# Row statistics of the latents taken inside the feed-forward, and their two normalisations as one reciprocal root

## The chip, the cores and the metric

The kernel runs on one core of a Trainium2 chip. The metric is device time in microseconds (us). Three runs of the kernel before took 1409.85, 1411.18 and 1411.53 us; the median, 1411.18, is the time before.

## The reference, cut to what matters

The kernel computes two layers of gated cross-attention with feed-forwards on x of 32 sequences x 128 rows x 128 columns, with a context of 77 rows a sequence. The change concerns the step between the first layer's feed-forward and the second layer's attention: x is updated by the feed-forward, and then normalised twice in a row, once by the outer function and once by the attention itself (in the reference, x there is called "latents").

```python
def _layernorm(x, axis=-1, eps=1e-05):
    m = jnp.mean(x, axis=axis, keepdims=True)
    v = jnp.var(x, axis=axis, keepdims=True)
    return (x - m) / jnp.sqrt(v + eps)
...
def layer_norm(x, gamma, beta):            # inside _L1_xattn_ref
    mu = jnp.mean(x, axis=-1, keepdims=True)
    var = jnp.var(x, axis=-1, keepdims=True)
    return (x - mu) * jax.lax.rsqrt(var + EPS) * gamma + beta
...
x = x + jnp.tanh(g_ffn[0]) * _L0_ffn_ref(_layernorm(x, axis=-1), ...)
x = x + jnp.tanh(g_xattn[1]) * _L1_xattn_ref(ctx_1024, _layernorm(x, axis=-1), ...)
```

With a row's variance v, the first normalisation multiplies by r = 1/sqrt(v + eps), which leaves a variance of v*r*r, and the second multiplies by 1/sqrt(v*r*r + eps). Their product is 1/sqrt(v + eps*(v + eps)), that is 1/sqrt(v*(1 + eps) + eps*eps).

## The kernel before, in words

All of x lies in SBUF as `w.X` (128 rows on the partitions, 32 sequences, 128 columns). The program is a chain of stages, each a block in which the five engines run their own instruction lists and meet at its end: `setup`, `split0`, `project0`, `attention0`, `feed_forward0`, `split1`, `attention1`, `split2`, `mixture`. Within a block the order on every engine is the order in which the Python code emits the instructions, and semaphores tie the engines together.

`feed_forward0` works on chunks of four sequences (k counts 8 chunks, c the four bodies of a chunk, n = 4k + c the sequences). A body on PE (L893 and above) turns one sequence's hidden values back to rows (`to_rows`, L885), runs nine convolution products for a later tile (`convolve`, L876) and projects an earlier sequence (`project`, L893). ACT takes tanh and a biased copy of each convolution tile (L935, L936) and a scaled, rounded copy of the turned rows (L944). POOL takes the rounding bias off (L831) and quantises the next chunks' input (L817, L823). SP turns the integers by DMA. DVE's list in a body c is:

1. `residual` of the sequence three bodies back (L1011): adds the projection to `w.X`. PE's next `project` waits for it, since there is one bank for projections.
2. In body 2: `rows_low` (L989).
3. `scale_of` (L1000 to L1005): the largest value of a row, its step and its reciprocal.
4. `multiply` (L993): the silu of a convolution tile, once ACT is done with it.
5. In bodies 0 and 1: `normalise`, two sequences of three chunks ahead (L973); in body 2: `scales_of` (L979 to L985). Chunks 5 to 7 have nothing ahead to normalise.

`split1` (the function `split_transposed`) normalises and transposes the context ("ctx" job) and then x ("x" job) into fp16 pairs in `kv`. PE, ACT and POOL take all eight groups of ctx before the first of x. ctx is normalised by POOL with factors that exist already; x is normalised by DVE (L416). Before x, DVE runs `latent_scale`: 32 statistics (`bn_stats`, L60), 32 aggregations (`bn_aggr`, L63), a reciprocal root by three Newton steps (L48 to L54, 12 operations), two products (L1083, L1084), a second root (12) and a last product (L1086). DVE's `normalise` waits on the semaphore `turned` of the x job; PE gives the first two signals at L441, ahead of its own x groups:

```python
for job in jobs:                        # PE's list in split_transposed
    ...
    pe.sem_inc(job.turned, 2)           # L441
    chunks(pe, job, turn)
```

After the x job, DVE runs `mask_keys` (L1061 to L1069), and `attention1` begins.

Of the kernel before, what the change touches and what calls it, by code (L numbers as in the profile page):

```python
# [9 lines left out]
ALU = mybir.AluOpType  # L10
# [3 lines left out]
B, S, D = 32, 128, 128  # L14
# [14 lines left out]
EPS = 1e-5  # L29
# [11 lines left out]
def late(x, least=1):  # L41

    return not isinstance(x, int) or x >= least


def rsqrt(dve, link, out, var, t1, t2):

    link(dve.tensor_scalar(t1, var, EPS, None, ALU.add))  # L48
    link(dve.tensor_single_scalar(t2.bitcast(INT32), t1.bitcast(INT32), 1, ALU.arith_shift_right))
    link(dve.tensor_scalar(out.bitcast(INT32), t2.bitcast(INT32), -1.0, float(0x5F3759DF), ALU.mult, ALU.add))  # L50
    for _ in range(3):
        link(dve.scalar_tensor_tensor(t2, out, -0.5, out, ALU.mult, ALU.mult))
        link(dve.tensor_tensor(t2, t2, t1, ALU.mult))
        link(dve.scalar_tensor_tensor(out, t2, 1.5, out, ALU.add, ALU.mult))  # L54


def row_statistics(dve, link, w, bn):

    for b in range(B):
        last = dve.bn_stats(bn[:, b], w.X[:, b])  # L60
    link(last)
    for b in range(B):
        last = dve.bn_aggr(w.mv[:, b], bn[:, b])  # L63
    link(last)


def linker(eng, sem, base=0):


    n = [0]  # L70

    def link(ins):
        n[0] += 1
        ins.then_inc(sem, 1)
        eng.wait_ge(sem, base + n[0])
    return link
# [692 lines left out]
def feed_forward0(nc, w, bank):  # L769
# [3 lines left out]
    with Memory(nc, "feed_forward0") as m:  # L773
# [5 lines left out]
        biased = m.sb("biased", [S, 2, HID])  # L779
        whole, ints = m.sb("whole", [S, CH, HID], FP16), m.sb("ints", [128, CH, M0, S], FP16)  # L780
        amax2, step2, scale2, out_of = m.sb("amax2", [S, 1]), m.sb("step2", [S, 1]), m.sb("scale2", [S, 2]), m.sb("out_of", [S, CH])
        t1, t2 = m.sb("t1", [S, B]), m.sb("t2", [S, B])
        (rsqrt_done, normed_in, scales, rounded_in, quant, turned, rows_hi, rows_lo, conved, activated, silued, returned,
         scale_in, biased_in, whole_in, projected, added, chain, achain, out_scale_in) = (
            m.sem(n) for n in ("rsqrt_done", "normed_in", "scales", "rounded_in", "quant", "turned", "rows_hi", "rows_lo",
# [9 lines left out]
        def chunks(body):  # L795
            for k in range(NCH):
                body(k, k % 2)

        def within(k, ahead):

            return not isinstance(k, int) or k + ahead < NCH

        def next_tile(k, u, c):

            return (within(k, 1), k + 1, 1 - u, c + 1) if c < CH - 1 else (within(k, 2), k + 2, u, 0)

        def behind(k, c, lag):

            first = isinstance(k, int) and k * CH + c < lag
            return (not first, k * CH + (c - lag), (c - lag) % CH, k if c >= lag else k - 1)  # L810
# [111 lines left out]
        def _(act):  # L922
# [24 lines left out]
            def body(k, u):  # L947
                for c in range(CH):
                    quantise(k, c)
                    more, chunk, _, t = next_tile(k, u, c)  # L950
                    if more:
                        activate(chunk, t)
                    if c == 1 and within(k, 2):
                        rows_high(k + 2, u)
# [8 lines left out]
        @block.vector  # L963
        def _(dve):
            LINKS = 2
            OUT_LINKS = 2

            def normalise(k, u, half):
                if half == 0 and late(k, 2):
                    dve.wait_ge(turned, k - 1)  # L970
                for c in range(2 * half, 2 * half + 2):
                    one = slice(k * CH + c, k * CH + c + 1)
                    last = dve.tensor_scalar(normed[:, u, c:c + 1], w.X[:, one, :], w.mv[:, one, 0:1], w.rstd[:, one],  # L973
                                             ALU.subtract, ALU.mult)
                last.then_inc(normed_in, 1)

            def scales_of(k, u):
                dve.wait_ge(normed_in, 2 * k + 2)
                dve.tensor_reduce(amax[:, u], normed[:, u], AX.X, ALU.max, apply_absolute_value=True).then_inc(chain, 1)  # L979
                dve.wait_ge(chain, k * LINKS + 1)  # L980
                if late(k, 2):
                    dve.wait_ge(quant, k - 1)
                dve.tensor_scalar(step_of[:, u], amax[:, u], 1e-5, 1.0 / 127.0, ALU.max, ALU.mult).then_inc(chain, 1)
                dve.wait_ge(chain, k * LINKS + 2)
                dve.reciprocal(scale[:, u], step_of[:, u]).then_inc(scales, 1)  # L985

            def rows_low(k, u):
                dve.wait_ge(rows_hi, k + 1)
                dve.tensor_tensor(rows_l[:, u], rows_t, rows_h[:, u], ALU.subtract).then_inc(rows_lo, 1)  # L989

            def multiply(k, u, t):
                dve.wait_ge(activated, k * M0 + (t + 1))
                dve.scalar_tensor_tensor(silu[:, u, t], tanh[:, t % 2], 1.0, pre[:, t % 2], ALU.add, ALU.mult).then_inc(silued, 1)  # L993

            def scale_of(k, c):
                n = k * CH + c
                dve.wait_ge(returned, n + 1)
                if not isinstance(k, int) or n >= 2:
                    dve.wait_ge(biased_in, n - 1)
                dve.tensor_reduce(amax2[:], bank[3 + c % 2][:, :], AX.X, ALU.max, apply_absolute_value=True).then_inc(achain, 1)  # L1000
                dve.wait_ge(achain, n * OUT_LINKS + 1)
                dve.tensor_scalar(step2[:], amax2[:], 2e-5, 1.0 / 127.0, ALU.max, ALU.mult).then_inc(achain, 1)
                dve.wait_ge(achain, n * OUT_LINKS + 2)
                dve.reciprocal(scale2[:, c % 2:c % 2 + 1], step2[:]).then_inc(scale_in, 1)
                dve.tensor_tensor(out_of[:, c:c + 1], step2[:], w.ffn_out[:], ALU.mult).then_inc(out_scale_in, 1)  # L1005

            def residual(n, c):
                row = w.X[:, n:n + 1, :]
                dve.wait_ge(projected, n + 1)
                dve.wait_ge(out_scale_in, n + 1)  # L1010
                dve.scalar_tensor_tensor(row, out_p.unsqueeze(1), out_of[:, c:c + 1], row, ALU.mult, ALU.add).then_inc(added, 1)  # L1011

            def body(k, u):
                for c in range(CH):
                    there, n, at, _ = behind(k, c, 3)
                    if there:
                        residual(n, at)
                    if c == 2 and within(k, 2):
                        rows_low(k + 2, u)
                    if c < CH - 1:  # L1020
                        scale_of(k, c + 1)
                    if c == CH - 1 and within(k, 1):
                        scale_of(k + 1, 0)
                    more, *tile = next_tile(k, u, c)
                    if more:
                        multiply(*tile)
                    if c < 2 and within(k, 3):
                        normalise(k + 3, 1 - u, c)
                    if c == 2 and within(k, 3):
                        scales_of(k + 3, 1 - u)  # L1030

            rsqrt(dve, linker(dve, rsqrt_done), w.rstd[:], w.mv[:, :, 1], t1[:], t2[:])
            for k in range(3):
                if k == 2:
                    rows_low(0, 0)
                    rows_low(1, 1)
                for half in range(2):
                    normalise(k, k % 2, half)
                scales_of(k, k % 2)
            for t in range(M0):  # L1040
                multiply(0, 0, t)
            multiply(1, 1, 0)
            scale_of(0, 0)
            chunks(body)
            for n in range(B - 3, B):
                residual(n, n % CH)


def mask_keys(w, kv, jobs):
# [24 lines left out]
def latent_scale(w):  # L1074

    def memory(m):
        t1, t2, r, v = (m.sb(n, [S, B]) for n in ("t1", "t2", "r", "v"))
        bn = m.sb("bn", [S, B, 6])

        def work(dve, link):  # L1080
            row_statistics(dve, link, w, bn)
            rsqrt(dve, link, r[:], w.mv[:, :, 1], t1[:], t2[:])
            link(dve.tensor_tensor(v[:], r[:], r[:], ALU.mult))  # L1083
            link(dve.tensor_tensor(v[:], v[:], w.mv[:, :, 1], ALU.mult))  # L1084
            rsqrt(dve, link, w.rstd[:], v[:], t1[:], t2[:])
            link(dve.tensor_tensor(w.rstd[:], w.rstd[:], r[:], ALU.mult))  # L1086
        return work
    return memory

# [815 lines left out]
```

## Time and profile before

| what | value |
|---|---|
| time before, median of three | 1411.18 us |
| profiled execution, its own time | 1409.91 us |
| its span | 1407.9 us |
| PE, PEld busy | 1186.7 us (84%), 889.4 us (63%) |
| DVE, ACT, POOL busy | 1085.4 us (77%), 931.6 us (66%), 903.1 us (64%) |
| mean granted clock of TensorE | 0.887 of full speed |

The busy shares are means over stages with different limits; no engine is busy all the time. The times below are microseconds from the start of the span. In the order of time each row has its start, its duration, the engine, the line and the operation, output<-input tiles and shapes, how many (xN), and in brackets the engine's idle time ahead of it with what ended it. PE means matmuls, PEld weight loads, PEq PE's sequencer.

### The profile page before, as it was taken

How to read it: one execution, taken by the hardware profiler on the slowest of the kernel's cores; microseconds unless marked ns; L12 is line 12 of the kernel's file. 1: busy time of each engine (PE TensorE's matmuls, PEld its weight loads, DVE VectorE, ACT ScalarE, POOL GpSimd, SP SyncE). 2: the span in 40 equal slices, each digit the busy share in tenths (PEclk: the TensorE clock that was granted, in tenths of full speed). 3: DMA queues.
4: the chain of work that ended last, by engine and by line, in shares of the span. 5: the costliest groups of instructions: out<-in, count | busy, mean ns of one | idle time of the engine just before them, and what ended most of it. 6: DMA issues, size and time to landing. Idle time of an engine off the chain costs nothing. (4 is left out here: it accounts for less than half of the span.)

```text
span 1407.9 us, 39161 instructions
## 1 busy us (share of the span) xinstructions
PE 1186.7 (84%) x14613; PEld 889.4 (63%) x14613; DVE 1085.4 (77%) x2846; ACT 931.6 (66%) x1858; POOL 903.1 (64%) x855
## 2 busy tenths in 40 slices
PE   1578999949874699999999999999994688888887
PEld 1445777734542488888887878787873355555555
DVE  5888888867868666767767676868675799998996
ACT  0668999936655488787887878787872455454554
POOL 0250999945767366676666666666663477777778
PEclk9669555559995799999999999999997799999999
DMA  9100000001220011111111211112111000000000
GB/s 228 55 1 1 13 16 16 16 10 27 42 53 1 1 32 32 32 32 32 25 32 32 32 25 32 32 32 30 31 29 23 1 2 9 8 7 7 7 8 16
DMA packets 121437, 37.30 MB, mean 26 GB/s; under 512 B 105876, under 2 KB 119612, under 8 KB 121276
## 3 DMA queue, kind: packets, MB, share of 16 engines
q1 hardware_dynamic: 110235, 31.70, 10.8%
q10 hardware_dynamic: 11040, 3.42, 1.0%
q8 instruction: 106, 1.74, 0.5%
q14 instruction: 56, 0.45, 0.1%
HBM read 9.92 MB, written 2.10 MB: 9 GB/s over the span
## 5 line engine op out<-in xcount | busy, mean ns | idle before, releaser
L1178 POOL TENSOR_TENSOR attention_pl_l<-attention_probs_l,attention_ph_l 128x512 f16<-128x512 f32 x128 | 148.4, 1159 | 180.3 <-ACT attention_ph_l L1348 180.3
L1412 DVE TENSOR_REDUCE attention_negmax<-bank 128x2 f16<-128x410 f32 x256 | 137.7, 579 | 136.3 <-PE bank L1257 136.0
L1594 POOL TENSOR_TENSOR mixture_hidden_l<-mixture_hidden,mixture_hidden_h 128x512 f16<-128x512 f32 x128 | 148.4, 1160 | 74.8 <-ACT mixture_hidden_h L1681 74.8
L612 POOL TENSOR_TENSOR attention_probs_l<-attention_probs,attention_probs_h 77x512 f16<-77x512 f32 x128 | 145.5, 1153 | 52.7 <-ACT attention_probs_h L694 48.5
L1178 POOL TENSOR_TENSOR attention_pl_c<-attention_probs_c,attention_ph_c 77x512 f16<-77x512 f32 x128 | 147.8, 1155 | 0.0
L1690 ACT ACTIVATE mixture_tanh<-bank 128x512 f32<-128x512 f32 x128 | 76.4, 597 | 105.3 <-PE bank L1641 105.3
L1639 PE MATMUL bank<-mixture_xs,moeh 128*128 128x512 f16 x256 | 98.2, 383 | 32.0 <-DVE mixture_hidden L1772 32.0
L1272 PEld LDWEIGHTS bank<-identh,attention_negmax 128*128 128x128 f16 (+1 forms) x1024 | 83.3, 107 | 55.7
L1240 PE MATMUL bank<-layer_kv,ah 128*128 128x128 f16 x1024 | 108.7, 220 | 11.1 <-PEq L89 11.0
L1348 ACT ACTIVATE attention_probs_l<-bank 128x512 f32<-128x512 f32 x128 | 76.4, 597 | 56.8 <-PE bank L1272 56.8
L1268 PE MATMUL bank<-attention_th,layer_kv 128*128 128x512 f16 (+1 forms) x256 | 97.0, 379 | 14.7 <-issue 14.5
L1240 PE MATMUL bank<-v1h,layer_kv 128*128 128x256 f16 (+1 forms) x512 | 105.9, 274 | 1.3 <-DVE attention_vl_c L1419 1.3
L1406 DVE SCALAR_TENSOR_TENSOR attention_tl<-bank,attention_th 128x512 f16<-128x512 f32 x128 | 87.8, 686 | 17.8 <-ACT attention_th L1339 17.8
L1764 DVE SCALAR_TENSOR_TENSOR mixture_half<-mixture_tanh,bank 128x512 f32<-128x512 f32 x128 | 87.3, 682 | 15.6 <-ACT mixture_tanh L1690 15.4
L1272 PE MATMUL bank<-identh,attention_negmax 128*128 128x128 f16 (+1 forms) x1024 | 98.9, 219 | 0.0
L1640 PE MATMUL bank<-mixture_xs,moel 128*128 128x512 f16 x256 | 97.7, 381 | 0.0
L1641 PE MATMUL bank<-mixture_xs,moeh 128*128 128x512 f16 x256 | 97.5, 381 | 0.0
L1286 PE MATMUL bank<-attention_vh_l,attention_ph_l 128*128 128x65 f16 x512 | 95.4, 194 | 2.0 <-POOL attention_pl_c L1178 2.0
L1270 PE MATMUL bank<-attention_tl,layer_kv 128*128 128x512 f16 (+1 forms) x256 | 97.0, 379 | 0.0
L1269 PE MATMUL bank<-attention_th,layer_kv 128*128 128x512 f16 (+1 forms) x256 | 97.0, 379 | 0.0
L1286 PE MATMUL bank<-attention_vh_c,attention_ph_c 77*128 77x65 f16 x512 | 95.7, 195 | 0.0
L1286 PE MATMUL bank<-attention_vl_l,attention_ph_l 128*128 128x65 f16 x512 | 95.6, 192 | 0.0
(323 smaller groups left out, 4788.0 us busy)
## 6 DMA issues: line engine op xcount, KB each, us to landing
X<-in_x SPq DMA_DIRECT2D x4, 512.0 KB, 9.2
out<-X SPq DMA_DIRECT2D x8, 256.0 KB, 2.3
attention_turned_h<-attention_heads_h SPq DMA_TRANSPOSE x96, 2.3
attention_turned_l<-attention_heads_l SPq DMA_TRANSPOSE x96, 2.3
ctx<-in_ctx SPq DMA_DIRECT2D x1, 1232.0 KB
setup_nat_w<-in_w SPq DMA_DIRECT2D x1, 1024.0 KB, 14.6
setup_nat_f<-in_fw ACTq DMA_DIRECT2D x2, 256.0 KB, 6.9
setup_nat_q<-in_q ACTq DMA_DIRECT2D x1, 512.0 KB, 8.3
```

The source lines that it names most:

```text
L612: pool.tensor_tensor(probs_l[:, n % SLOTS], probs[:, n % 2], probs_h[:, n % SLOTS], ALU.subtract).then_inc(p_split, 1)
L1178: last = pool.tensor_tensor(low[:, g % 2], whole[:, g % 2], high[:, g % 2], ALU.subtract)
L1240: last = pe.matmul(dst, x, y, start=i == 0, stop=i == 2)
L1268: pe.matmul(dst, kh, th[:, g], start=True, stop=False)
L1269: pe.matmul(dst, kl, th[:, g], start=False, stop=False)
L1272: last = pe.matmul(dst[:, h], negmax[:, g, h:h + 1].broadcast_to([S, width]), w.identh[:], start=False, stop=h == HG - 1)
L1286: last = pe.matmul(mix[:, h], x, y, start=i == 0, stop=i == len(products) - 1)
L1412: last = dve.tensor_reduce(negmax[:, g, 2 * i:2 * i + 2], score[i], AX.X, ALU.max, negate=True)
L1594: pool.tensor_tensor(hidden_l[:, e % 4, j], hidden[:, e % 2, j], hidden_h[:, e % 4, j], ALU.subtract).then_inc(hid_lo, 1)
L1639: pe.matmul(dst, wh, xs[:, u, 0], start=True, stop=False)
L1640: pe.matmul(dst, wl, xs[:, u, 0], start=False, stop=False)
L1641: last = pe.matmul(dst, wh, xs[:, u, 1], start=False, stop=True)
```

## The change

The helper `row_statistics` goes. In `feed_forward0`, DVE takes the statistics of a sequence in the same body as its residual, behind the silu and ahead of `normalise` or `scales_of`, and aggregates them one body later, behind the next residual. The last sequence's pair stands at the end of the block. In `latent_scale`, one scaling and one reciprocal root remain (the root's helper adds eps itself, so that its argument is v*(1 + eps) + eps*eps).

```diff
-def row_statistics(dve, link, w, bn):
-    for b in range(B):
-        last = dve.bn_stats(bn[:, b], w.X[:, b])
-    link(last)
-    for b in range(B):
-        last = dve.bn_aggr(w.mv[:, b], bn[:, b])
-    link(last)
...
+            def statistics(n):
+                dve.wait_ge(added, n + 1)
+                dve.bn_stats(bn[:, n % 2], w.X[:, n]).then_inc(bn_done, 1)
+
+            def aggregate(n):
+                dve.wait_ge(bn_done, n + 1)
+                dve.bn_aggr(w.mv[:, n], bn[:, n % 2])
+
             def body(k, u):
                 for c in range(CH):
                     there, n, at, _ = behind(k, c, 3)
                     if there:
                         residual(n, at)
+                    if there and n:
+                        aggregate(n - 1)
...
                     if more:
                         multiply(*tile)
+                    if there:
+                        statistics(n)
                     if c < 2 and within(k, 3):
                         normalise(k + 3, 1 - u, c)
...
             for n in range(B - 3, B):
                 residual(n, n % CH)
+                aggregate(n - 1)
+                statistics(n)
+            aggregate(B - 1)
...
         def work(dve, link):
-            row_statistics(dve, link, w, bn)
-            rsqrt(dve, link, r[:], w.mv[:, :, 1], t1[:], t2[:])
-            link(dve.tensor_tensor(v[:], r[:], r[:], ALU.mult))
-            link(dve.tensor_tensor(v[:], v[:], w.mv[:, :, 1], ALU.mult))
+            link(dve.tensor_scalar(v[:], w.mv[:, :, 1], 1.0 + EPS, EPS * EPS - EPS, ALU.mult, ALU.add))
             rsqrt(dve, link, w.rstd[:], v[:], t1[:], t2[:])
-            link(dve.tensor_tensor(w.rstd[:], w.rstd[:], r[:], ALU.mult))
```

## Rows read from the trace of the kernel before

**Rows 1.** The page's first line: the span.

```profile
span 1407.9 us, 39161 instructions
```

**Rows 2.** Windows, steady feed-forward: stretch, length, busy us by engine, clock, DMA share, GB/s.

```profile
320.00:400.00 80.00, 72.40 (x446) 40.43 (x444) 63.54 (x184) 51.82 (x84) 51.70 (x67) 1.00 0.19 37
```

**Rows 3.** Order of time from the last residual to x's first normalisation.

```profile
422.69 0.35 DVE L1011 SCALAR_TENSOR_TENSOR X<-bank,feed_forward_out_of,X 128x128 f32<-128x128 f32 x1 [1.19 <-PE bank L893]
423.36 6.29 DVE L60 BATCH_NORM_STATS2 split_bn<-X 128x6 f32<-128x128 f32 x32 [0.32 <-PEq L89]
...
429.68 2.22 DVE L63 BATCH_NORM_AGGREGATE mv<-split_bn 128x2 f32<-128x6 f32 x32
...
441.50 0.19 DVE L1086 TENSOR_TENSOR rstd<-rstd,split_r 128x32 f32<-128x32 f32 x1
...
442.34 0.78 PE L438 MATMUL bank<-ident,split_normed_ctx 77*128 77x77 f32 x4 [1.72 <-POOL split_normed_ctx L416]
442.70 3.75 DVE L416 TENSOR_SCALAR split_normed_x<-X,mv,rstd 128x128 f32 x12 [1.00 <-PEq L441]
```

**Rows 4.** Order of time, three of PE's eight ctx groups.

```profile
429.92 0.77 PE L438 MATMUL bank<-ident,split_normed_ctx 77*128 77x77 f32 x4 [2.03 <-POOL split_normed_ctx L416]
...
432.37 0.77 PE L438 MATMUL bank<-ident,split_normed_ctx 77*128 77x77 f32 x4 [1.67 <-POOL split_normed_ctx L416]
...
434.87 0.78 PE L438 MATMUL bank<-ident,split_normed_ctx 77*128 77x77 f32 x4 [1.73 <-POOL split_normed_ctx L416]
```

**Rows 5.** Order of time, end of the first attention and DVE's first row after it.

```profile
300.97 0.35 DVE L733 SCALAR_TENSOR_TENSOR X<-bank,tg,X 128x128 f32<-128x128 f32 x1 [2.14 <-PE bank L667]
...
302.17 0.18 DVE L48 TENSOR_SCALAR feed_forward_t<-mv 128x32 f32<-128x32 f32 x1 [0.30 <-PEq L89]
```

**Rows 6.** Line 60, the statistics: durations min/median/max in ns.

```profile
L60 DVE BATCH_NORM_STATS2 split_bn<-X x32: 274/276/295, 423.4 to 429.4; 128x6 f32<-128x128 f32 x32
```

**Rows 7.** Order of time, one steady chunk of the feed-forward.

```profile
361.74 0.69 ACT L944 ACTIVATE feed_forward_biased<-bank,feed_forward_scale 128x512 f32<-128x512 f32 x1
...
362.51 1.49 POOL L831 TENSOR_SCALAR feed_forward_whole<-feed_forward_biased 128x512 f16<-128x512 f32 x1 [1.56 <-ACT feed_forward_biased L944]
...
363.51 0.35 DVE L1011 SCALAR_TENSOR_TENSOR X<-bank,feed_forward_out_of,X 128x128 f32<-128x128 f32 x1
...
364.00 0.38 PE L893 MATMUL bank<-w2t,feed_forward_ints 128*128 128x128 f16 x4 [0.71 <-DVE X L1011]
...
367.96 0.69 ACT L944 ACTIVATE feed_forward_biased<-bank,feed_forward_scale 128x512 f32<-128x512 f32 x1
...
368.72 0.80 DVE L973 TENSOR_SCALAR feed_forward_normed<-X,mv,rstd 128x128 f32<-128x128 f32 x1
368.83 1.49 POOL L831 TENSOR_SCALAR feed_forward_whole<-feed_forward_biased 128x512 f16<-128x512 f32 x1
369.44 0.33 DVE L973 TENSOR_SCALAR feed_forward_normed<-X,mv,rstd 128x128 f32<-128x128 f32 x1
369.70 0.34 DVE L1011 SCALAR_TENSOR_TENSOR X<-bank,feed_forward_out_of,X 128x128 f32<-128x128 f32 x1
...
370.19 0.38 PE L893 MATMUL bank<-w2t,feed_forward_ints 128*128 128x128 f16 x4 [0.80 <-DVE X L1011]
```

**Rows 8.** Order of time, two residuals and projections of the last bodies.

```profile
394.40 0.35 DVE L1011 SCALAR_TENSOR_TENSOR X<-bank,feed_forward_out_of,X 128x128 f32<-128x128 f32 x1
...
394.90 0.39 PE L893 MATMUL bank<-w2t,feed_forward_ints 128*128 128x128 f16 x4
...
405.41 0.34 DVE L1011 SCALAR_TENSOR_TENSOR X<-bank,feed_forward_out_of,X 128x128 f32<-128x128 f32 x1
...
405.92 0.39 PE L893 MATMUL bank<-w2t,feed_forward_ints 128*128 128x128 f16 x4
```

**Rows 9.** Order of time, a two-input POOL operation and a DVE normalisation in `split1`.

```profile
448.44 1.14 POOL L467 TENSOR_TENSOR layer_kv<-split_whole_x,layer_kv 128x512 f32 x1 [0.43 <-ACT layer_kv L455]
448.52 1.15 DVE L416 TENSOR_SCALAR split_normed_x<-X,mv,rstd 128x128 f32 x1
```

More of the change, by code:

```diff
@@ L781, in feed_forward0 @@
         amax2, step2, scale2, out_of = m.sb("amax2", [S, 1]), m.sb("step2", [S, 1]), m.sb("scale2", [S, 2]), m.sb("out_of", [S, CH])
-        t1, t2 = m.sb("t1", [S, B]), m.sb("t2", [S, B])
+        t1, t2, bn, bn_done = m.sb("t1", [S, B]), m.sb("t2", [S, B]), m.sb("bn", [S, 2, 6]), m.sem("bn_done")
         (rsqrt_done, normed_in, scales, rounded_in, quant, turned, rows_hi, rows_lo, conved, activated, silued, returned,
@@ L1076, in memory @@
     def memory(m):
-        t1, t2, r, v = (m.sb(n, [S, B]) for n in ("t1", "t2", "r", "v"))
-        bn = m.sb("bn", [S, B, 6])
+        t1, t2, v = (m.sb(n, [S, B]) for n in ("t1", "t2", "v"))
         def work(dve, link):
-            row_statistics(dve, link, w, bn)
-            rsqrt(dve, link, r[:], w.mv[:, :, 1], t1[:], t2[:])
-            link(dve.tensor_tensor(v[:], r[:], r[:], ALU.mult))
-            link(dve.tensor_tensor(v[:], v[:], w.mv[:, :, 1], ALU.mult))
+            link(dve.tensor_scalar(v[:], w.mv[:, :, 1], 1.0 + EPS, EPS * EPS - EPS, ALU.mult, ALU.add))
             rsqrt(dve, link, w.rstd[:], v[:], t1[:], t2[:])
-            link(dve.tensor_tensor(w.rstd[:], w.rstd[:], r[:], ALU.mult))
         return work
```

## The prediction

> **What bounds the kernel now.** I read the busy time by stretches first, then the order of time around the end of the feed-forward, then one steady chunk of the feed-forward and its last bodies. The kernel is one chain of stages with a barrier between them; the change touches two neighbours, `feed_forward0` (302 to 423 us) and `split1` (from 423 us). In the steady feed-forward, PE is busy 72.40 of 80.00 us and DVE 63.54 [rows 2]: PE leads, but DVE has little to spare, so the question is whether DVE work added there falls into gaps.
>
> At the end of the feed-forward the last residual starts on DVE at 422.69, and 0.67 us later DVE begins `split1` with 32 statistics (6.29 us, so 0.20 each), 32 aggregations (2.22, 0.07 each) and a chain of dependent small operations whose last starts at 441.50 and takes 0.19 [rows 3]. That is 18.33 us of DVE time, and the change takes most of it away. But the next row of DVE is the one to read: the first normalisation of x starts at 442.70 after an idle 1.00 us, and what ended the wait is PE's sequencer at line 441, not DVE itself [rows 3]. Line 441 is `pe.sem_inc(job.turned, 2)`; PE reaches it for the x job only after all eight groups of the ctx job, the last of which starts at 442.34 [rows 3]. The ctx job runs PE, ACT and POOL and needs nothing of DVE. So the DVE chain lies beside the ctx job and was ready 1.00 us before it was wanted.
>
> **The change part by part.**
>
> *What leaves split1.* From 431.90 to 441.69 DVE ran 27 dependent operations, 0.36 us each; 13 are left (one scaling, twelve of the root), an estimate of 4.7 us, so DVE would be ready at about 428 in place of 441.69. It then waits for PE's signal as now, only longer. Worth of the 13.6 us taken away: 0. What hid them is the ctx job; what is late next is that same job.
>
> One side effect is possible. PE's ctx groups start at 429.92, 432.37 and 434.87 [rows 4]: 2.45 us apart while DVE aggregates, 2.50 while DVE runs the root. With the root over early, later groups may run at 2.45. Five groups by 0.05 would be 0.25; as the shorter root now falls on the first groups, I take -0.15, with bounds 0 and -0.5.
>
> *What enters the feed-forward: its end.* The last residual is followed by a statistic that waits for it, and an aggregation that waits for that; the aggregation of the row before fits into the first wait. The first attention ends in the same three operations: there the residual starts at 300.97 and the next stage's first DVE row at 302.17, 1.20 us later [rows 5], against 0.67 now [rows 3]. DVE's last row holds the barrier, so +0.53, with nothing beside it to cover it. Bounds 0.4 and 0.6.
>
> *The steady chunks.* Each row gets a statistic behind its silu (0.20) and an aggregation behind its residual (0.07), 8.6 us in all. POOL doesn't stretch a statistic: 274 to 295 ns over the 32 that ran beside POOL [rows 6]. Neither added wait stops DVE inside the loop: the residual that a statistic waits for is over a whole `scale_of` earlier, the statistic that an aggregation waits for a body earlier.
>
> In a chunk of 12.8 us PE stands still twice, each time before a projection that waits for DVE's residual: at 364.00 (0.71 idle, residual from 363.51) and at 370.19 (0.80 idle, residual from 369.70) [rows 7]; 0.49 from a residual's start to its projection. The first residual stands behind `scales_of`, the second behind two normalisations. One statistic is now ahead of each. Aggregations follow the residuals, and are swallowed by DVE's waits for ACT later in the body.
>
> First stall: the residual of 363.51 moves by 0.20, and the projection, the convolution after it and ACT with it. Second stall: the silu waits for ACT (+0.20) and has its own statistic behind it (+0.20), so the first normalisation would start at 369.12 in place of 368.72. But that normalisation took 0.80 us, and the next one 0.33 [rows 7]: it was held by POOL, whose operation started at 368.83, and the second one started 0.61 after POOL did. DVE's lateness is absorbed as long as POOL's operation starts when it did. That operation needs ACT's result of 367.96, ready at 368.65; POOL follows ACT by 0.08 (ACT 361.74 + 0.69, POOL 362.51) [rows 7]. ACT 0.20 later gives 368.93 for POOL, +0.10, and the second normalisation and the residual move by this 0.10. So a cycle pays 0.10 of its 0.40. Three cycles have both statistics (the second stalls of chunks 2 to 4), +0.30; the first stall of chunk 4 has no POOL hold behind it, +0.20. Together +0.50 (chunks and rows are counted from 0). Bounds: 0 if POOL hides all, 4 x 0.40 = 1.6 if nothing.
>
> *The last bodies, which normalise nothing ahead.* PE runs without a gap there, yet by a hair: residual 394.40 and projection 394.90, residual 405.41 and projection 405.92 [rows 8], 0.50 and 0.51 where 0.49 is the least. A statistic of 0.20 ahead pushes such a projection by 0.18; this reaches the silu of the body after next through convolution and ACT, so every other of the 7 bodies from 394 to 411 adds 0.18: 3.5 x 0.18 = +0.63. Bounds 0 and 7 x 0.20 = 1.4.
>
> *Sum.* -0.15 + 0.53 + 0.50 + 0.63 = +1.5 us. The profiled execution took 1409.91 us (span 1407.9 [rows 1]), so 1411.4; the median of the three runs shown is 1.27 above it, so 1412.7 us.
>
> **A rule weighed.** In the trace, POOL's one-input operation of 368.83 lasts 1.49 us, but a normalisation of DVE ran within it in 0.33 from 369.44 [rows 7]; POOL's two-input operation at 448.44 (1.14 us) held a normalisation begun 0.08 after it for 1.15, to its end [rows 9]. The Trainium skill ("SBUF — State Buffer", Who interferes with whom) has the port pair that the two engines share as an exclusive lock for the whole instruction, whoever starts first, against such DVE operations in a two-port mode. The trace agrees at 448.44 and not at 368.83. By this rule the change would be slower, as in rival 1.
>
> **The rivals.**
>
> 1. *Held to POOL's end (slower).* Now the normalisation starts 0.11 ahead of POOL's operation; after the change 0.19 behind it (369.12 against 368.93). If a DVE operation that comes second is held to the end, as at 448.52, it starts at 368.93 + 1.49 = 370.42, and the residual follows two normalisations of 0.26 later, at 370.94 in place of 369.80: 1.14 a cycle, three cycles 3.4, in all +4.9: 1416.1. It decides from the point at which the statistic moves the normalisation past POOL's start. For: rows 9. Against: the 0.33 of rows 7 inside the same POOL operation.
> 2. *No cover in the loop (slower or same).* 1.6 + 1.4 + 0.53 - 0.15 = +3.4, 1414.6; since 2.8 us is the edge of what can be told, a part of it counts as no change. Against: the 0.80 of the held normalisation.
> 3. *All covered in the loop.* +0.53 - 0.15 = +0.4, 1411.6. For: PE's gaps are stalls that POOL also causes. Against: the hair of 0.01 to 0.02 in rows 8.
> 4. *The shorter chain counts (faster).* If x's normalisation could start when DVE is ready, 13.6 us would go, less the 1.65 above: about 1399. Against it is the releaser of the 442.70 row; only a reading of that row that is wrong would allow it. A milder form, ctx groups all quicker by 0.05 and loop free, still ends near no change.
>
> **How the numbers follow.** A measurement of this kernel can tell about 0.2%, 2.8 us. Forecast 48 in 100, rival 1 12, rival 2 13, rival 3 20, rival 4 7. Faster: rival 4, 0.07. Slower: rival 1, 8 of rival 2's 13, 3 of the forecast's 48: 0.23. The rest 0.70. Range 1409.6 to 1416.5: the low end is rival 3 less 2 us for the scatter of runs (1409.85 to 1411.53 shown), the high end takes in rivals 1 and 2; rival 4 and a little more stay out.
>
> **What would show it.** In the order of time, x's first normalisation should follow the barrier at the same distance as now (442.70 - 423.36 = 19.3 us), with DVE idle some 14 us before it, ended by PE's sequencer at the same statement; a distance several us shorter makes my main step wrong. The first DVE row of `split1` should be about 1.65 us later than 423.36, with 1.2 us from the last residual to it. In the chunks, the held normalisation should take under 0.80, and residual to residual 12.8 to 13.0 us; 14 would mean rival 1. The projections near 394 and 405 should show a short wait for X.

## The result, and the profile after

The changed kernel took 1413.47 us (median of 16 runs, 1411.92 to 1414.39), the kernel before 1409.65 us beside it (16 runs, 1408.62 to 1411.53): a ratio of 1.0025, 95% interval 1.0017 to 1.0033. A second comparison gave 1.0024 (1.0013 to 1.0035). So the change makes the kernel slower by some 3.5 us, more than the 2.8 us that the prediction took as the least that can be told; the forecast was +1.5.

The page after, first lines, against [rows 1]: DVE is less busy than before (1085.4 us), and the span is 3.1 us longer.

```profile
span 1411.0 us, 39147 instructions
## 1 busy us (share of the span) xinstructions
PE 1186.4 (84%) x14613; PEld 888.9 (63%) x14613; DVE 1080.3 (77%) x2832; ACT 930.2 (66%) x1858; POOL 901.2 (64%) x855
```

The same window of the steady feed-forward as [rows 2] shows where: DVE went from 63.54 to 68.28 us busy, PE from 72.40 to 70.05. PE gets through less of its work in 80 us.

```profile
320.00:400.00 80.00, 70.05 (x432) 39.23 (x431) 68.28 (x217) 49.65 (x81) 50.98 (x67) 1.00 0.19 37
```

The order of time around the end of the stage, against [rows 3]. Three things are to be seen. From the last residual (425.23) to the next stage's first DVE row (426.44) it is 1.21 us, 0.67 before. DVE's root is over soon after; then DVE waits 16.13 us, still ended by PE's sequencer (line 441 is line 431 here). And x's first normalisation stands 19.08 us behind the stage's first DVE row, 19.34 before.

```profile
425.23 0.35 DVE L1001 SCALAR_TENSOR_TENSOR X<-bank,feed_forward_out_of,X 128x128 f32<-128x128 f32 x1 [0.91 <-PE bank L883]
425.50 0.17 DVE L1009 BATCH_NORM_AGGREGATE mv<-feed_forward_bn 128x2 f32<-128x6 f32 x1
425.62 0.29 DVE L1005 BATCH_NORM_STATS2 feed_forward_bn<-X 128x6 f32<-128x128 f32 x1
425.95 0.18 DVE L1009 BATCH_NORM_AGGREGATE mv<-feed_forward_bn 128x2 f32<-128x6 f32 x1
426.44 0.18 DVE L1085 TENSOR_SCALAR split_v<-mv 128x32 f32<-128x32 f32 x1 [0.30 <-PEq L79]
...
445.52 0.64 DVE L406 TENSOR_SCALAR split_normed_x<-X,mv,rstd 128x128 f32 x2 [16.13 <-PEq L431]
```

PE's ctx groups, against [rows 4], are now 2.43 us apart:

```profile
433.01 0.78 PE L428 MATMUL bank<-ident,split_normed_ctx 77*128 77x77 f32 x4 [1.99 <-POOL split_normed_ctx L406]
435.44 0.78 PE L428 MATMUL bank<-ident,split_normed_ctx 77*128 77x77 f32 x4 [1.66 <-POOL split_normed_ctx L406]
```

A steady chunk, against [rows 7]. The row to look for is the 0.62 of `step_of` at 377.10: four elements a partition, 0.17 before. The projection behind it waits 1.36 us in place of 0.71. The held normalisation (383.26) takes 0.51 in place of 0.80.

```profile
370.55 0.34 DVE L1001 SCALAR_TENSOR_TENSOR X<-bank,feed_forward_out_of,X 128x128 f32<-128x128 f32 x1
...
376.21 1.49 POOL L821 TENSOR_SCALAR feed_forward_whole<-feed_forward_biased 128x512 f16<-128x512 f32 x1 [1.56 <-ACT feed_forward_biased L934]
377.10 0.62 DVE L973 TENSOR_SCALAR feed_forward_step_of<-feed_forward_amax 128x4 f32<-128x4 f32 x1
377.85 0.35 DVE L1001 SCALAR_TENSOR_TENSOR X<-bank,feed_forward_out_of,X 128x128 f32<-128x128 f32 x1
378.34 0.38 PE L883 MATMUL bank<-w2t,feed_forward_ints 128*128 128x128 f16 x4 [1.36 <-DVE X L1001]
...
383.08 1.49 POOL L821 TENSOR_SCALAR feed_forward_whole<-feed_forward_biased 128x512 f16<-128x512 f32 x1 [0.26 <-ACT feed_forward_biased L934]
383.26 0.51 DVE L963 TENSOR_SCALAR feed_forward_normed<-X,mv,rstd 128x128 f32<-128x128 f32 x1
383.69 0.33 DVE L963 TENSOR_SCALAR feed_forward_normed<-X,mv,rstd 128x128 f32<-128x128 f32 x1
383.95 0.34 DVE L1001 SCALAR_TENSOR_TENSOR X<-bank,feed_forward_out_of,X 128x128 f32<-128x128 f32 x1
384.43 0.38 PE L883 MATMUL bank<-w2t,feed_forward_ints 128*128 128x128 f16 x4 [0.71 <-DVE X L1001]
```

From residual to residual this is a first stretch (over `scales_of`) of 377.85 - 370.55 = 7.30 us and a second (over the held normalisation) of 383.95 - 377.85 = 6.10; before they were 6.65 and 6.19. A chunk takes 13.39 in place of 12.84.

The sum by stages, from the profiles: first to last residual of the feed-forward 87.68 us (84.87 before, +2.8), end of the stage +0.5, ctx job -0.25, all ahead of the first residual -0.3 and all behind x's first normalisation +0.3. That is the 3.1 us of the span.

### The profile page after: what moved, and what is told of

Its sections match the earlier page's. It is cut to its first block and busy times, and to the rows that moved or that the text cites. A ratio compares the mean times of both kernels' runs of the same rounds, so it can differ in the third digit from the quotient of the medians.

```text
span 1411.0 us, 39147 instructions
## 1 busy us (share of the span) xinstructions
PE 1186.4 (84%) x14613; PEld 888.9 (63%) x14613; DVE 1080.3 (77%) x2832; ACT 930.2 (66%) x1858; POOL 901.2 (64%) x855
```

## The experiments

Theory 1: the excess over the forecast is a hold. Ahead of `scales_of`, the statistic moves `step_of` to a moment at which POOL's operation keeps it out. Theory 2, the rival: it is DVE's load as such, wherever the 8.6 us stand. Beside this, the main step of the prediction (the chain in `split1` is worth nothing, because the ctx job covers it) had to be tried alone.

The lengths in this table are from DVE's residual rows of each profile (us): first and second stretch and chunk as above, and the first to the last residual. Ratio and interval are against the kernel before, run beside it.

| kernel | first, second stretch, chunk | first to last residual | ratio, interval |
|---|---|---|---|
| before | 6.65, 6.19, 12.84 | 84.87 | 1 |
| changed | 7.30, 6.10, 13.39 | 87.68 | 1.0025 (1.0017 to 1.0033) |
| changed, again | 7.30, 6.10, 13.40 | 87.22 | 1.0024 (1.0013 to 1.0035) |
| one root alone | 6.65, 6.19, 12.85 | 84.86 | 1.0006 (0.9997 to 1.0015) |
| statistic behind | 6.82, 6.35, 13.17 | 86.25 | 1.0017 (1.0008 to 1.0026) |
| statistic ahead of the silu | 6.65, 6.10, 12.75 | 84.69 | 1.0003 (0.9994 to 1.0012) |
| statistic twice | 7.17, 6.14, 13.31 | 88.64 | 1.0026 (1.0017 to 1.0035) |
| step in two-input form | 6.84, 6.10, 12.94 | 85.83 | 1.0012 (1.0003 to 1.0021) |
| ahead of the silu, jobs in turns | 6.65, 6.10, 12.75 | 84.64 | 0.9960 (0.9947 to 0.9974) |
| before, jobs in turns | 6.65, 6.17, 12.82 | 84.78 | 1.0034 (1.0021 to 1.0046) |

**One root alone.**

```diff
             row_statistics(dve, link, w, bn)
-            rsqrt(dve, link, r[:], w.mv[:, :, 1], t1[:], t2[:])
-            link(dve.tensor_tensor(v[:], r[:], r[:], ALU.mult))
-            link(dve.tensor_tensor(v[:], v[:], w.mv[:, :, 1], ALU.mult))
+            link(dve.tensor_scalar(v[:], w.mv[:, :, 1], 1.0 + EPS, EPS * EPS - EPS, ALU.mult, ALU.add))
             rsqrt(dve, link, w.rstd[:], v[:], t1[:], t2[:])
-            link(dve.tensor_tensor(w.rstd[:], w.rstd[:], r[:], ALU.mult))
```

> Only the single root of the change; the 64 statistics stay in split1. My theory: DVE's chain in split1 lies beside the ctx job, so 14 operations less (27 to 13, about 4.9 us of DVE at 0.36) move nothing: time of the kernel before within 0.3 us, x's first normalisation still about 19.3 us behind the stage's first statistic, DVE idle before it about 6 us in place of 1.00, ended by PE's sequencer. Rival (the chain counts): 4.9 us faster. A small side effect, ctx groups 2.45 in place of 2.50 us apart once DVE is done, may give 0.1 us.

No change can be told, and DVE's idle time ahead of x grew from 1.00 to 5.88 us, ended as before by PE's sequencer. The 4.9 us went into waiting; the rival falls.

```profile
435.99 0.19 DVE L54 SCALAR_TENSOR_TENSOR rstd<-split_t,rstd 128x32 f32<-128x32 f32 x1
442.06 1.15 DVE L416 TENSOR_SCALAR split_normed_x<-X,mv,rstd 128x128 f32 x4 [5.88 <-PEq L441]
```

**The statistic behind `normalise` and `scales_of`.**

```diff
                     if more:
                         multiply(*tile)
-                    if there:
-                        statistics(n)
                     if c < 2 and within(k, 3):
                         normalise(k + 3, 1 - u, c)
                     if c == 2 and within(k, 3):
                         scales_of(k + 3, 1 - u)
+                    if there:
+                        statistics(n)
```

> The changed kernel with each statistic moved behind normalise or scales_of, so still ahead of the next residual. Theory 1 (a hold by POOL): in the changed kernel the statistic moves the step_of operation from 0.70 to 0.89 us behind the start of POOL's operation, where POOL holds it 0.45 us; four chunks lose 0.45 each. Behind scales_of the statistic can't do this: step_of back to 0.17 us (0.62 in the changed kernel), first stall to second stall's projections 6.66 + 0.20 = 6.86 us (7.30 changed, 6.66 before), chunk 13.1 us (13.39 changed, 12.84 before), total about 1.1 us under the changed kernel. Theory 2 (DVE's load as such): the place in the body does not matter, chunk 13.4 and the time of the changed kernel.

The first stretch is 6.82 and `step_of` never over 0.18 us; the span is 1.2 us under the changed kernel's (1409.8 against 1411.0). With the same count of DVE operations, theory 2 would have left all that alone. (The two ratios, 1.0017 and 1.0025, have intervals that overlap; it is the rows that decide.) The second stretch grew to 6.35, since the statistic now stands behind the hold and can't be swallowed by it. The two tile rows of `step_of` (minimum, median and maximum in ns), of the changed kernel and then of this one:

```profile
L973 DVE TENSOR_SCALAR feed_forward_step_of<-feed_forward_amax x8: 169/398/623, 306.7 to 390.5; 128x4 f32<-128x4 f32 x8
```

```profile
L973 DVE TENSOR_SCALAR feed_forward_step_of<-feed_forward_amax x8: 169/170/182, 306.3 to 389.1; 128x4 f32<-128x4 f32 x8
```

**The statistic ahead of the silu.**

```diff
+                    if there:
+                        statistics(n)
                     more, *tile = next_tile(k, u, c)
                     if more:
                         multiply(*tile)
-                    if there:
-                        statistics(n)
```

> The changed kernel with each statistic moved ahead of the silu, where DVE waits for ACT 0.64 and 1.05 us in the two bodies that matter. Theory 1: neither residual nor step_of is late any more, chunk 12.84 to 12.9 us, first to last residual 84.9 to 85.2 us (84.87 before, 87.68 changed); what stays is 0.54 at the end of the stage less 0.26 in the ctx job: total +0.3 us against the kernel before, about 2.8 under the changed one. Theory 2: same DVE work in the loop, so chunk 13.4 and the time of the changed kernel.

The loop's cost is gone: 84.69 us from first to last residual, and the kernel can't be told from the one before. DVE waits for ACT at that place, and the statistic fits into the wait: behind it the silu still waits 0.58 us, where it waited 1.05 in the kernel before. The chunk is even 0.09 shorter than before; why was not tried.

```profile
366.04 0.29 DVE L1005 BATCH_NORM_STATS2 feed_forward_bn<-X 128x6 f32<-128x128 f32 x1
366.90 0.69 DVE L983 SCALAR_TENSOR_TENSOR feed_forward_silu<-feed_forward_tanh,feed_forward_pre 128x512 f32<-128x512 f32 x1 [0.58 <-ACT feed_forward_pre L926]
```

**The statistic twice.**

```diff
+            def spare(n):
+                dve.wait_ge(added, n + 1)
+                dve.bn_stats(bn_spare[:, n % 2], w.X[:, n])
...
                     if there:
+                        spare(n)
                         statistics(n)
```

The tile `bn_spare` is not read.

> The changed kernel with every statistic of the loop taken twice (the second result is not used): 0.20 us of DVE more ahead of each residual. Theory 1: the hold ends when POOL lets go, so the first stall's stretch stays at 7.30 us and step_of takes about 0.42 in place of 0.62; the held normalisation takes 0.20 less as well; chunk 13.4 to 13.5 us; the bodies that normalise nothing add some 0.5, the end of the stage 0.2: total +0.7 to +1.2 us against the changed kernel. Theory 2: chunk 13.8 us, total +2.3 us or more against the changed kernel.

A part of theory 1 fell here. I had taken the hold to end at a fixed moment, so that a later `step_of` would wait less. It did not wait at all:

```profile
376.95 1.49 POOL L822 TENSOR_SCALAR feed_forward_whole<-feed_forward_biased 128x512 f16<-128x512 f32 x1 [1.96 <-ACT feed_forward_biased L935]
```

```profile
377.77 0.17 DVE L974 TENSOR_SCALAR feed_forward_step_of<-feed_forward_amax 128x4 f32<-128x4 f32 x1
```

The reason is to be seen in the first of these rows: POOL's operation started later as well, and `step_of` came 0.82 us behind it, not 1.09. The three places known by then are 0.70 (before: free), 0.82 (here: free) and 0.89 (changed: held for 0.45). So the first stretch has no hold, and doubling the statistics made the chunk shorter than the changed kernel's. (7.17 is 6.65 + 0.52, where two statistics would be 0.40; where the rest comes from was not looked into.) From first to last residual it is +0.96 us against the changed kernel, but 0.88 of that stands behind the nineteenth residual, in bodies that normalise nothing, where some 0.5 was expected; and the total, for which 0.7 to 1.2 was expected, can't be told from the changed kernel's by the ratios. So theory 1 is not confirmed by this run. Theory 2, which wanted a chunk of 13.8, falls.

**`step_of` in another form.** One instruction is changed, and a constant tile set once:

```diff
-                dve.tensor_scalar(step_of[:, u], amax[:, u], 1e-5, 1.0 / 127.0, ALU.max, ALU.mult).then_inc(chain, 1)
+                dve.scalar_tensor_tensor(step_of[:, u], amax[:, u], 1e-5, part127[:], ALU.max, ALU.mult).then_inc(chain, 1)
...
+            dve.memset(part127[:], 1.0 / 127.0)
```

> The changed kernel with one instruction of scales_of in another form: step_of as scalar_tensor_tensor with a small constant tile as second input, in place of tensor_scalar. Everything else stays, so DVE's count of operations does too. Theory 1 (POOL holds this form of DVE operation from between 0.82 and 0.89 to about 1.3 us behind the start of its own): the two-input form is not held there; step_of takes 0.15 to 0.2 us in place of 0.62, the first stall's stretch 6.8 to 6.9 us (7.30 changed, 6.65 before), chunk 13.0 to 13.2 us, total 0.9 to 1.8 us under the changed kernel. Theory 2 (any DVE operation that lands there is held, or it is the load): step_of 0.62 and the changed kernel's time.

At the same place, 0.89 us behind POOL's start, the two-input form took 0.16 us:

```profile
373.22 1.49 POOL L822 TENSOR_SCALAR feed_forward_whole<-feed_forward_biased 128x512 f16<-128x512 f32 x1 [1.56 <-ACT feed_forward_biased L935]
```

```profile
374.11 0.16 DVE L974 SCALAR_TENSOR_TENSOR feed_forward_step_of<-feed_forward_amax,feed_forward_part 128x4 f32<-128x4 f32 x1
```

The first stretch is 6.84, that is 6.65 and one statistic; the median was 1410.10 us, the changed kernel's 1411.74 in the same comparison. The order of operations is the same, so these 1.6 us are what the hold costs, as far as medians whose intervals overlap can say; from first to last residual it is 87.68 less 85.83, 1.85 us, where four holds of 0.45 are 1.8. (The chunk, 12.94, came out just under the range given. It is 0.10 above the kernel before, which is what the prediction worked out for a cycle.)

**The changed kernel again**, without an edit.

> The changed kernel once more, beside the others on the same chip: the 0.25% over the kernel before again, chunk 13.39 us, step_of 0.62 us in four chunks.

The ratio repeated. The hold was there in three chunks of this profile, not four (the first of them has 6.84 and 0.17). From first to last residual this profile has 87.22 us, 0.46 less than the other one of the same kernel: one hold less, 0.45. In the chunk without the hold `step_of` came 0.89 us behind POOL's start, as in the others, but passed, and POOL's operation took 1.52 us in place of 1.49. The two rows, of POOL and of DVE:

```profile
348.24 1.52 POOL L821 TENSOR_SCALAR feed_forward_whole<-feed_forward_biased 128x512 f16<-128x512 f32 x1 [1.56 <-ACT feed_forward_biased L934]
```

```profile
349.13 0.17 DVE L973 TENSOR_SCALAR feed_forward_step_of<-feed_forward_amax 128x4 f32<-128x4 f32 x1
```

All eight `step_of` of this profile:

```profile
L973 DVE TENSOR_SCALAR feed_forward_step_of<-feed_forward_amax x8: 169/176/623, 305.6 to 388.9; 128x4 f32<-128x4 f32 x8
```

**Taking the cover away.** In `split_transposed`, the loops of PE, ACT and POOL are turned inside out for `split1`, so that ctx and x groups come in turns, with the first signals of both jobs ahead of the loop (PE's part is shown):

```diff
+        def take_turns(eng, what):
+            if together:
+                for k in range(NCH):
+                    for job in jobs:
+                        getattr(job, what)(k, k % 2)
...
                 pe.sem_inc(job.turned, 2)
-                chunks(pe, job, turn)
+            take_turns(pe, "turn")
```

It was run with the statistic ahead of the silu, and with the kernel before.

> The changed kernel with the statistic ahead of the silu, and in split1 PE, ACT and POOL take the ctx and x groups in turns in place of all ctx first. Theory (cover): DVE is ready 3 us behind the barrier now, but the ctx job's order hides that; with the groups in turns x's first normalisation starts within 4 us of the stage's first DVE row (19.1 in the changed kernel), POOL's 1.73 + 0.75 + 1.13 = 3.61 us a pair sets the pace, some 31 us from the barrier to POOL's last subtraction in place of 39: total 4 to 8 us under the kernel before (the low end if POOL's two-input subtractions and DVE's normalisations hold each other up). Rival (split1 is bound by the sum of the two jobs on one engine whatever the order): no gain.

> The kernel before, without the change, with the same turns in split1: the price of the DVE chain once its cover is gone. Theory (cover): the first x group waits for DVE's 18.3 us and everything queued behind it on PE, ACT and POOL waits too; then POOL's 3.61 us a pair for about seven pairs: total 5 to 10 us over the kernel before, and 12 to 16 us over the changed kernel with the same turns. Rival: the chain is cheap even then, both within 3 us of each other.

With the change, x's first normalisation starts 3.45 us behind the stage's first DVE row (422.27), released by DVE's own root, and POOL's last subtraction ends at 453.93, 31.7 us behind that row (39.2 before). The kernel took 1402.75 us, where the kernel before took 1408.47 and the changed kernel 1411.74 beside it.

```profile
422.27 0.18 DVE L1097 TENSOR_SCALAR split_v<-mv 128x32 f32<-128x32 f32 x1 [0.30 <-PEq L79]
...
425.72 0.39 DVE L415 TENSOR_SCALAR split_normed_x<-X,mv,rstd 128x128 f32 x1 [0.48 <-DVE rstd L54]
```

```profile
452.81 1.12 POOL L468 TENSOR_TENSOR layer_kv<-split_whole_x,layer_kv 128x512 f16<-128x512 f32 x1
```

Without the change, the same turns lose: x starts 15.06 us behind the first DVE row (421.44), and POOL stands still for 12.49 us ahead of its first subtraction for x.

```profile
421.44 0.29 DVE L60 BATCH_NORM_STATS2 split_bn<-X 128x6 f32<-128x128 f32 x1 [0.32 <-PEq L89]
...
436.50 2.31 DVE L425 TENSOR_SCALAR split_normed_x<-X,mv,rstd 128x128 f32 x8 [0.48 <-DVE rstd L1098]
```

```profile
440.40 1.13 POOL L478 TENSOR_TENSOR layer_kv<-split_whole_x,layer_kv 128x512 f16<-128x512 f32 x1 [12.49 <-ACT layer_kv L465]
```

That median is 1412.88, 10.1 us over the other. This is the price of the chain without cover. I expected 12 to 16, and 5 to 10 over the kernel before (it was 4.4). POOL stood still beside the dependent operations, and they took 6.0 us (430.01 to 436.02), not the 9.8 of the kernel before, where four of them took 1.09 to 1.13 us each beside POOL, this one the first:

```profile
431.93 1.13 DVE L48 TENSOR_SCALAR split_t<-mv 128x32 f32<-128x32 f32 x1
```

## Why the prediction was right, and where not

The measured 1413.47 is 0.8 us from the forecast of 1412.7, and that is luck: two misses of opposite sign, +1.5 and -2.3, nearly cancel. The forecast stood on 1411.18 as the time before, and the kernel before was at 1409.65 in that comparison; the change cost 3.8 us by the medians where 1.5 was forecast, and it fell on the side that had 23 in 100. The sign given for the chunks, 12.8 to 13.0 us from residual to residual, was missed too: it was 13.39.

*What leaves split1: right.* Nothing was gained, at the same statement as the row of [rows 3] said, and the one-root run shows it alone. The side effect on the ctx job was -0.25, forecast -0.15: the groups run at 2.43 once DVE is still. (The 13 operations that stay took 2.96 us, where the prediction estimated 4.7 from 0.36 each, the mean beside POOL; with DVE waiting behind them, that costs nothing.)

*The end of the stage: right.* +0.54, forecast +0.53 from the first attention's end.

*The second stall: right.* A stretch of 6.10 in place of 6.19: the statistic was swallowed by the hold of the normalisation, and POOL's own start moved it, as worked out (+0.10 behind +0.20).

*The first stall: the step that was mis-sized.* "The residual of 363.51 moves by 0.20" was the sum of one statistic. It moved by 0.65: 0.20, and 0.45 of a hold on `step_of`, in the four chunks that have both. That is 4 x 0.45 = 1.8 us. From the third residual to the nineteenth the changed kernel lost 2.50 us; less the holds it is 0.70, where the forecast has 0.30 + 0.20 + 0.18. I had read the hold on the normalisation from a row and did not ask which other operation of that form would now meet POOL; `scales_of` was counted as moved, not as moved into something. With this term taken out, in the two-input form, the same change costs 1410.10 less 1408.47, 1.6 us, and the forecast was 1.5.

*The last bodies: too high.* From the nineteenth residual on it lost 0.29; the forecast's rest was 0.45.

*Rival 1 (held to POOL's end) did not happen where it was placed.* The normalisation came 0.18 us behind POOL's start and was let go at the same moment as one that came ahead of it: the second one starts 0.61 behind POOL's start in [rows 7] (369.44 - 368.83) and here (383.69 - 383.08). The nearest to it is `step_of`, which came 0.89 us behind the start of such a POOL operation and ended 0.02 us behind its end (377.72 against 377.70). *Rival 2* has the measured size, but not the mechanism: the second stall was covered, and with the form of one instruction changed half of the loss is gone. *Rival 4* is excluded by the one-root run and by the changed kernel's own row (19.08 us behind the stage's first DVE row, 19.34 before); only where the jobs take turns is the chain worth something, 10.1 us.

## What to carry to other kernels

Work that is taken off an engine is worth what the next wait on that engine says: read the releaser of the row behind it, and if that is another engine's order, change the order, or the saving turns into idle time. Work that is added to an in-order loop belongs ahead of an instruction that already waits for another engine, not behind it (here 84.69 us from first to last residual against 87.68). And a shift by a fraction of a microsecond is not only a delay: look at what the shifted instructions, the tiny ones too, run beside after it.

## What the runs showed of the hardware

A POOL operation of 128x512 with one input (1.49 us) kept `tensor_scalar` of DVE out not for its whole length but in two spans. All places here are counted in us from the start of POOL's operation; they are taken from the ten profiles of this case.

The first span runs to about 0.36 us. Normalisations that came 0.12 us ahead of the start to 0.18 behind it ended at 0.69 to 0.72, their usual 0.33 behind some 0.36 (but for one, below); those at 0.61 took 0.33. The second starts at about 0.89: `step_of` took 0.17 at 0.82, and at 0.89 it took 0.62 in seven of the eight cases that the changed kernel's two profiles have, which ends at 1.51, just behind POOL's own end. If it took its usual 0.17 once it was let go, that was at 1.34 (an estimate). Normalisations that came at 1.08 to 1.17 took 0.49 to 0.40 and three at 1.29 to 1.30 took 0.33, which puts the end of the span at 1.24; the two figures differ, and why stays open. At the edges either can win, and the other waits: in the eighth case `step_of` took 0.17 and POOL's operation 1.52 us, and in the run with the statistic behind, one normalisation that came 0.12 ahead passed in 0.34 while POOL's operation took 1.57. The `tensor_scalar` of `scale_of`, with one element a partition, took 0.15 to 0.16 us wherever it fell.

The Trainium skill ("SBUF — State Buffer", Who interferes with whom) has one lock for the whole instruction, whoever issues first. That one waits for the other agrees; the free time from 0.36 to 0.89 does not. The same section of the Trainium skill has a DVE operation with two SBUF inputs contend with a GpSimd instruction that reads SBUF, over a shared read interface. POOL's operation here reads SBUF, and the two-input `step_of` passed at 0.89 in 0.16 us, so a lock for the whole instruction does not fit there either. Two-input operations of one element a partition (L995 of the changed kernel) took 0.47 to 0.53 us at 0.09 to 0.15, 0.26 at 0.37 and their usual 0.14 from 0.60 on. That would fit if POOL's reading came early and its writing late, which no run here shows by itself.

Statistics of the changed kernel took 0.28 to 0.30 us wherever they fell:

```profile
L1005 DVE BATCH_NORM_STATS2 feed_forward_bn<-X x32: 280/285/295, 339.5 to 425.6; 128x6 f32<-128x128 f32 x32
```
